# Decoder layer on one core: four cross attention units in a row before two self units, and a new table of priorities

**Trace summary.** How to read it: one execution, slowest core, us unless ns; L and a number is a source line. 1 busy time by engine, 2 the same in 40 slices (tenths; PEclk the granted TensorE clock), 3 DMA queues, 4 the chain that set the end, 5 groups by cost and what they waited for, 6 DMA issues and landing times.

```text
span 395.5 us, 11330 instructions
## 1 busy us (share of the span) xinstructions
PE 372.8 (94%) x3803; PEld 286.2 (72%) x3803; DVE 296.0 (75%) x1163; ACT 291.6 (74%) x795; POOL 131.8 (33%) x187
## 2 busy tenths in 40 slices
PE   8888999999999999998889689999999999999996
PEld 6776878778777767776666455655668888878885
DVE  3987988897599888766845967466678898698663
ACT  4053897798679979999996758978876666677562
POOL 3667341220321333161311392025053633334320
PEclk9999999999999999999999989999999999999999
DMA  7998963465362321320020335346251312212101
GB/s 192 203 277 275 340 176 88 134 179 167 58 196 92 73 68 43 93 68 16 26 64 2 123 125 181 139 172 215 83 189 44 107 36 73 70 36 84 49 13 58
DMA packets 23079, 45.76 MB, mean 116 GB/s; under 512 B 2776, under 2 KB 14664, under 8 KB 23024
## 3 DMA queue, kind: packets, MB, share of 16 engines
q1 hardware_dynamic: 20976, 37.70, 31.5%
q0 software_dynamic: 2048, 7.34, 6.4%
HBM read 26.69 MB, written 18.35 MB: 114 GB/s over the span
## 4 chain that ended last, share of the span: by engine, by line
PE 65%; DVE 13%; ACT 11%; DMA 5%; issue 4%; SPq 1%; POOL 0%; ACTq 0%; DVEq 0%
PE ps L870 48%; PE ps L873 17%; DVE sc L1279 3%; ACT sc L1618 2%; ACT pT L1626 2%; DMA xbo<-in_x 2%; DMA kv<-kd_d,idk 1%; ACT u L1689 1%; ACT pT L1612 1%; ACT u L1687 1%; DMA kd_d<-kd 1%; DMA xs<-xs_d 1%; ACT u L1691 1%; DVE st L1226 1%; DVE scs L1289 1%
## 5 line engine op out<-in xcount | busy, mean ns | idle before, releaser
L1618 ACT ACTIVATE sc<-sc,nm 112x375 f32<-112x375 f32 x128 | 77.2, 620 | 4.0 <-DVE nm L1279 3.8
L1279 DVE CUSTOM_DVE_ANT_0 sc<-ps,mkb 112x375 f32<-112x375 f32 x128 | 65.2, 542 | 11.1 <-PE ps L870 10.9
L870 PE MATMUL ps<-wm,xsT 128*128 x168 | 59.3, 500 | 1.4 <-DVE kd L1472 0.8
L873 PEld LDWEIGHTS ps<-cst,sc 112*125 112x125 f32 x384 | 47.2, 188 | 10.5 <-issue 4.2
L873 PE MATMUL ps<-cst,sc 112*125 112x112 f32 x384 | 54.4, 280 | 0.5
L1626 ACT ACTIVATE pT<-ps 125x448 f32<-125x448 f32 x96 | 51.5, 558 | 3.3 <-PE ps L873 3.0
L870 PEld LDWEIGHTS ps<-wm,xsT 128*128 128x128 f32 x168 | 31.3, 193 | 24.6 <-issue 22.7
L870 PE MATMUL ps<-cxT,cqT 32*112 32x375 f32 x256 | 28.5, 517 | 2.5 <-DVE nm L1279 1.0
L1289 DVE CUSTOM_DVE_ANT_0 scs<-ps,cst 112x112 f32<-112x112 f32 x128 | 27.3, 267 | 2.7 <-PE ps L873 1.3
L1472 DVE SCALAR_TENSOR_TENSOR kd<-ps,u 128x512 f32<-128x512 f32 x21 | 14.4, 688 | 18.3 <-ACT u L1691 14.0
L1829 POOL DMA_INDIRECT xs_d<-y,idu x16 | 16.2, 1015 | 33.6 <-DVE idu L1378 18.1
(11 more groups left out here) (229 smaller groups left out, 926.5 us busy)
## 6 DMA issues: line engine op xcount, KB each, us to landing
kd_d<-kd SPq DMA_DIRECT2D x21, 384.0 KB
xs_d<-xs SPq DMA_DIRECT2D x8, 896.0 KB, 8.6
wm<-in_wmoe SPq DMA_DIRECT2D x8, 768.0 KB, 5.0
cxp<-in_ctx SPq DMA_DIRECT2D x8, 420.4 KB
cxT<-in_ctxT SPq DMA_DIRECT2D x32, 93.8 KB, 3.7
xs<-xs_d SPq DMA_DIRECT2D x21, 128.0 KB, 2.0
mki<-in_mask SPq DMA_DIRECT2D x8, 164.1 KB, 6.3
out<-xbo SPq DMA_DIRECT2D x8, 112.0 KB, 1.9
```

The source lines that it names most:

```text
L870: return e.matmul(o, l, r, start=start, stop=stop)
L873: return e.transpose(o, i, ident[0:n, 0:n])
L1279: e.tensor_tensor_reduce(sc[:, m % RS, j, :], ps[0:S, bk, 0:NK], mkb[:, b % 2, :], 1.0, 3e38, ALU.add, ALU.min, nm[:, m % RS, j:j + 1]).th ...
L1618: e.activation(sc[:, n % RS, j, :], sc[:, n % RS, j, :], ACT.Exp, bias=nm[:, n % RS, j:j + 1], scale=-1.0).then_inc(a_ex, 1)
```

**Timings so far.**

| | before |
|---|---|
| median of 3 runs (lowest, highest) | 395.95 us (395.94, 397.52) |
| profiled execution | 397.27 us |
| its span, and what lies outside it | 395.5 us, 1.8 us |
| busy: PE, DVE, ACT, POOL | 372.8, 296.0, 291.6, 131.8 us |
| mean granted TensorE clock | 0.996 |

**Computes.**

```
x = x + self_attention(layernorm(x))           # 16 heads of 16, causal
x = x + cross_attention(layernorm(x), ctx)     # 16 heads of 16, 375 keys, masked
x = x + ffn(x)

# ffn:
scores = softmax(rms_norm(x) @ Wg.T);  rw, sel = top_k(scores, 2)
# the rows of each batch are sorted by expert; q, k, v, f are projections of the chosen expert's rows
g = log_sigmoid(f) / 8;  slot = 1 - exp(g);  q, k = silu(q), silu(k)
# gated slot attention: a scan over chunks of 64 in the reference, with states hk and hv
out = rms_norm(sum over the two experts of rw * o) @ Wo.T
```

**Change tried.**

`UNITS` gives a batch's four cross units in a row and then the two self units of the batch three further on, where it gave two cross units, the two self units, and two cross units. The table `BIAS` is replaced as a whole (two of its lines are shown), so that the scheduler writes another order on every engine. No stage is added or taken away: the same instructions, waits and transfers are issued in another order. The new file's line numbers are 3 smaller.

```diff
 UNITS = ([("s", b, h) for b in range(3) for h in range(2)]
          + [u for b in range(NB) for u in
-            [("c", b, 0), ("c", b, 1)]
-            + ([("s", b + 3, 0), ("s", b + 3, 1)] if b + 3 < NB else []) + [("c", b, 2), ("c", b, 3)]])
+            [("c", b, g) for g in range(4)] + ([("s", b + 3, 0), ("s", b + 3, 1)] if b + 3 < NB else [])])
...
 BIAS = {
...
-    "P": {"W": 289.1, "gk": -1681.2, "mkb": -31.8, "qTf": -216.9, "qg": -2843.6, "qgf": -289.7, "sbs": 74.9,
...
+    "P": {"bq": 1438.6, "gk": 963.2, "mkb": 1978.2, "qTf": 4481, "qg": 1091.3, "qgf": 2417.9, "sbs": -16.5,
```

More of the change, by code:

```diff
@@ L112 @@
 BIAS = {
[4 rows of a table removed]
-          "pkf": -5089, "pvc": 1024.3, "pvs": 6856.2, "pvx": 74.1, "qTx": 3617.4, "qgT": 87.4, "qk": 197.9,
-          "regs": 26.8, "siT": 2830.6, "sta": -1398, "stx": 2468.8, "tm": -20, "tpc": 613.1, "tqs": -1226.1,
[6 rows of a table removed]
[L125 to L130, removed]
[5 rows of a table removed]
-    "S": {"gx": 959.8, "kd": -23.4, "late": 194.9, "later": -301, "ldctxT": -508.6, "ldmask": 139.2,
-          "zero": 566.6},
[4 rows of a table added]
+          "ovx1": -117, "pkf": -374, "pvc": 951.8, "pvs": 5123.8, "pvx": 1306.5, "qTx": 2740.4, "qgT": -918.7,
+          "siT": 936.3, "sta": -604.5, "stx": 396.6, "tpc": 957.5, "tqs": -879.3, "v": 3956.1, "xnT0": 4178.8,
[6 rows of a table added]
+          "q2m": 1029.1, "qk": -232.3, "rwa": 431.9, "rwb": 87.3, "sbs": 51, "si": -2397.4, "slots": -145,
+          "stats0": 6.4, "stats1": 298.2, "stats2": 2050.4, "tb0": 224.2, "tb2": -124.3, "tb4": -122.5,
+          "tb5": 25, "top": 184.6, "v": 0.5, "xn0": 33.7, "xn1": -9.6, "y": 177.7},
+    "A": {"cpc": 3311.3, "cross_q": 29, "dec": 2712.8, "dre": -906.2, "exc": 1675.8, "fT": 161.4, "fs": -57.3,
+          "kTx": -382.1, "oTc": 2362.9, "oTs": 83.4, "onT0": -73.8, "onT1": 2477.7, "ones": 772.7, "q": 1066.9,
+          "qTx": -550.6, "qe": 5707, "qgT": 37.8, "qx": 429.3, "rwe": 763.5, "siT": -140.1, "sig": -233.5,
[3 rows of a table added]
+    "S": {"gx": -2346.4, "kd": -10.5, "late": 131.9, "later": 632.4, "ldctx": 122.7, "ldctxT": -179.4,
+          "ldmask": -569.9, "out": -7.9},
 }
```

**Outcome.** The edit saved 1.1% of the run time.

The changed kernel takes 392.03 us (median of 4 runs, 390.43 to 393.23), the kernel before 396.47 us beside it (median of 4). The ratio is 0.9894, with a 95% interval of 0.9865 to 0.9923: 1.1% faster. The profiled execution, one of the four, took 393.04 us, with a span of 391.2 us: 4.23 us less than the 397.27 us of before.

A forecast was written before the change was run, and what follows sets the result against it. It took PE to bound attention to 120 us, PE and ACT together to 200 us; −1.0 −0.8 −2.0 −0.4 = −4.2 us off the median 395.95 gave 391.8, said as 392.0 us; range 388.5 to 397.8 us.

The forecast's parts named there:

- Start: Up to the first cross scores: PE work done earlier, partly eaten by waits; −1.0 us, from −3.7 to +1.4.
- The eight stages: PE stages newly ahead of the first cross scores: four transposes of s20 and s21, their pv, three small ones; 3.7 us.
- Middle: Attention, 12 pure cross units at its end instead of 14: less PE idling; −0.8 us, from −4.6 to +5.3.
- The much faster rival: The middle of attention wins all its 4.64 us and the start 2 us: 387 us; chance 0.11.
- The slower rival: Four cross units in a row end on ACT in batches 0 to 4, PE loses 5.3 us: 398 us; chance 0.17.
- Seam: From the end of attention to the experts: batch 7's list chain starts earlier, waits go; −2.0 us, from −3.4 to 0.
- The chain step: After T, the last cross projection's start: yT 7 after a 1.6 us wait, pkf 5 at T+23.8; gain 2.4 us.
- the rival of the clock: New waits before the last projection and yT 7 halve PE's clock for pkf 0 and pvx 0: 1.1 us, making 393 us.
- The better clock: Between attention and the experts: no run of waits that drops PE's clock; 1.0 us more gain in the range.
- the bound at nothing: Between attention and the experts: gx 3 and 4 ahead of kd 0 and 1 hold up DVE's store buffers; gain 0.
- Into the scan: Way into the scan, W 5 and W 6 ahead of gathers: R 0's 0.50 us wait goes; −0.4, from −1.0 to +2.0.
- bound of +2.0 by late gathers: On the way into the scan: gathers issued behind W 5 and W 6 land late for R 0, up to 2.0 us.

The follow-up runs named there:

- seam_old: The changed kernel with the order of before on all five engines from the end of attention to pkf 5; 398.03 us, ratio 1.0034.
- experts_old: The changed kernel with the order of before on all five engines from behind pkf 4 to the end; 402.06 us, ratio 1.0187.
- seam_fill: The changed kernel with batch 6's yT and logits and two tiles ahead of PE's last projection, pkf 0 ahead of yT 7; 392.83 us.
- fill_kd2: The kernel `seam_fill` with kd 2 ahead of gx 5 on SP, as before; 393.21 us, ratio 0.9919.
- yt7_late: The changed kernel with batch 7's yT and logits behind pkf 1 again, as before; 396.64 us, ratio 1.0013.
- act_load_after: The changed kernel with 32 small unused activations added on ACT, one behind each exponential of batches 4 and 5; 394.3 us in one execution.
- start_old: The changed kernel with the order of before on PE, DVE, ACT and POOL up to the first cross scores; 398.04 us, ratio 1.0056.

**Why the prediction was right, point by point.**

The forecast was 392.0 us and −4.2 us on the profiled execution; measured are 392.03 us and −4.23 us. That is closer than its terms deserve: two of four were far off, and their errors cancelled, which is luck. By PE's idle time in the windows:

- **Start: −1.0 forecast, +0.9 in the profiled execution.** The step named what is late, POOL's statistics of batch 0, and priced it at POOL's 3.61 us; the trace shows it on PE as well, where the projection of batch 0 stands behind transposes of s20 and s21 and starts at 32.99 instead of 28.52 us. The eight stages do run early, but the first scores came at 40.20 us, not at 37 to 38. The sign is one execution's: PE's 1.12 us of waiting for the load of `wxs` is in the +0.9. In the six other kernels here that start with the same order on PE (`seam_old`, `experts_old`, `seam_fill`, `fill_kd2`, `yt7_late`, `act_load_after`) the scores came at 39.09 to 39.69 us, 3.1 to 3.7 us later than before, against 3.7 us of work done early. The term is about zero. The way from the first scores to the last pv is the same within 0.06 us in those without added load, so what the start loses passes on to the end of attention in full.
- **Middle: −0.8 forecast, −3.75 from 120 to 200 us and −0.4 before.** The place was right, the size and the reason were not. "PE and ACT together" was read from busy shares, 75.4 and 75.5 of 80 us, and ACT's 4.15 us for a cross unit from durations that overlap: the next instruction starts 0.50 us behind the start of an exponential and 0.43 behind that of a copy, so a unit is 4×0.50 + 3×0.43 = 3.3 us of ACT. The run with added load shows that ACT could take 3 us more in the kernel before at no price, measured from the first cross scores. The much faster rival had put the whole 4.64 us here, and most of it came. The slower rival's mechanism, four cross units in a row stalling on ACT, did not appear: PE idles 0.71 us from 40 to 120 us. What the kernel before loses is a set of waits of 0.2 to 0.9 us for DVE's and ACT's chains at places where the order has nothing else ready. That the new order as a whole has something ready there is shown; which part of order or table does it is not: single moves do not reproduce it, and other sequences of units do not either.
- **Seam: −2.0 forecast.** The chain step holds closely where the clock stays up: yT 7 at T+3.74 and T+3.73 (T+3.8 forecast), its wait 1.32 us (1.6), pkf 5 at T+23.99 and T+24.21 (T+23.8). In the profiled execution of the changed kernel the rival of the clock came as described, 0.53 near the projection, and pkf 5 stood at T+25.45: 1.2 to 1.5 us of the gain, where I had put 1.1. So this execution gained 0.9 us from 200 to 240 us, and by that difference an estimate of 2.1 to 2.3 us without the fall. The better clock, which had 1.0 us of the range, did come in most executions (last section). The danger that I named with the bound at nothing, SP's order holding up DVE's store buffers, is real: `seam_fill` lost its gain to kd 2, and `act_load_after` 1.08 us.
- **Into the scan: −0.4 forecast, −0.8 in idle time behind 240 us**, with no wait at R 0. The bound of +2.0 by late gathers did not come. No experiment isolates this term.

The sum was right because the start and the seam, with its clock, fell short by 3.0 us, and the middle and the way into the scan gave 3.7 us more, less 0.6 us by which PE's busy time grew. That the whole lies on PE's waits in these four places is borne out; how much lies in each was not foreseen.

**What to carry to other kernels.**

Busy shares near each other on two engines do not say that both bind: adding a known load to one of them, and reading how far the end moves, tests it in one run. The load is counted by how far it moves the next start, not by its busy time, which was over twice as much here, and the end is timed from a point behind which nothing else differs. Where a scheduler's priorities are fitted to one sequence, sequence and table are one thing: either alone, a piece of one inside the other, or a hand-mended wait cost more than 4 us here, as much as the change won. A gain at one place must be followed to the next queue: kd 2 behind four loads took back 1.2 us within five tiles in `seam_fill`.

**What the runs showed of the hardware that I had not expected.**

The granted clock of 0.5 near the seam comes and goes between executions with the same order on PE: it fell at pkf 1 in `fill_kd2`, and not at all in `seam_fill`; it fell at 209.9 us in the changed kernel, and not in `experts_old` and `start_old`, which have its order there. Where it came it cost 1.1 us (the kernel before, at 228.7 us), 1.2 to 1.5 (the changed kernel) and 1.6 at the place itself (`fill_kd2`), as much as a term of the forecast. Idle gaps of PE, by which the prediction explains the fall, do not tell these executions apart.

The order does change how often it comes. Of the kernel before, 51 executions were timed beside the experiments, and the mean granted clock was 0.982 to 0.996 in them, never 1.000. (The mean does not say where the clock fell; in the windows of the two profiled executions it is 1.00 outside 200 to 240 us.) Of the changed kernel's four, three have 1.000, and so have four of six of `seam_fill` and of `fill_kd2`. The profiled execution is the one of the four with the fall (0.995).

The changed kernel's executions, 390.43 to 393.23 us, spread over 2.8 us, and the three with a clock of 1.000 span all of it, so the clock does not explain that spread. One source of spread is in the traces: the load of `wxs` at the start. PE waited for it 1.12 us in the changed kernel, 0.94 in `seam_old` and not at all in `experts_old`; the first cross scores came at 40.20, 39.69 and 39.09 us, and the last pv at 205.11, 204.62 and 204.00.
